# Cross attention: rows and dots turn in another PSUM bank, statistics and query spreading move in the engines' order

### What does this kernel compute?

```python
x = x + _L0_xattn_ref(_layernorm(x), ctx_1024, ctx_1024, ...)
# _L0_xattn_ref
q = heads(query @ Wq.T + bq) * (1.0 / math.sqrt(D))
k = heads(key @ Wk.T + bk)
v = heads(value @ Wv.T + bv)
attn = jax.nn.softmax(jnp.einsum('bhqd,bhkd->bhqk', q, k), axis=-1)
out = jnp.einsum('bhqk,bhkd->bhqd', attn, v)
x_out = out @ Wo.T + bo
# of the linear attention that follows, each core needs the largest key feature of all rows:
stab = jnp.max(jnp.einsum('bhnd,md->bhnm', k * d ** -0.25, proj))
```

### What does the change do?

The output rows are turned in `ptrans` and not in `kbank[0]`, by a call that stands behind the sum of the values and not ahead of it. The dots of all but the last tiles go to `ptrans` instead of `kbank[1]`, and wait for the copy of the probabilities that lay there. Each piece of tile work waits for the bank that it uses. On VectorE the statistics, the sum of the heads and `split_q` change places. GpSimd spreads the high part of the queries as soon as it is rounded, and the low part later. Rounding and splitting of the later layer's weights move to other batches.

```diff
+        def dots_step(t, c):
+            return BPT * (t + 3) + 1 + c
+        def dots_area(t, c):
+            return ptrans if dots_step(t, c) < BATCHES else kbank[1]
+        def turned_o_area(t):
+            return ptrans[:, 0:DIM].rearrange("p (c t) -> p c t", c=CH) if BPT * (t + 1) < BATCHES else tile_area[0]
...
         def is_weight_step(n):
-            return n % BPT == 1 and FIRST_WEIGHT_TILE <= n // BPT < FIRST_WEIGHT_TILE + QHEADS
-        WQK_STEP = FIRST_WEIGHT_TILE * BPT + 1
+            return n % BPT == 0 and FIRST_WEIGHT_TILE <= n // BPT < FIRST_WEIGHT_TILE + QHEADS
+        WQK_STEP = FIRST_WEIGHT_TILE * BPT
...
 (GpSimd, spread_q: high part only)
-                    pool.wait_ge(q_split, t + 1)
+                    pool.wait_ge(q_rounded, t + 1)
 (GpSimd, the low part in spread_q_lo, and the order within a step)
+                if projects_q(n - 1) > 0:
+                    spread_q(projects_q(n - 1), 0)
+                if norms_at(t, b - 1, 2):
+                    refine_rstd(1 + t, slice(t + EARLY, t + EARLY + 1), norm_kinds(t))
+                if projects_q(n - 2) > 0:
+                    spread_q_lo(projects_q(n - 2), 1)
                 if n + 3 < BATCHES:
                     split_ctx(n + 3)
+                if projects_q(n - 1) > 0:
+                    spread_q_lo(projects_q(n - 1), 0)
+                    spread_q(projects_q(n - 1), 1)
...
-                if norms_at(t, b, 2):
-                    refine_rstd(1 + t, slice(t + EARLY, t + EARLY + 1), norm_kinds(t))
-                if projects_q(n) > 0:
-                    spread_q(projects_q(n), 0)
-                if projects_q(n - 1) > 0:
-                    spread_q(projects_q(n - 1), 1)
...
 (VectorE, behind copy_probsT(n - 1) and find_max(n))
+                if projects_q(n - 1) > 0:
+                    split_q(projects_q(n - 1))
...
+                if 0 < n <= BATCHES:
+                    sum_heads(n - 1)
+                if n + 2 < BATCHES:
+                    split_k(n + 2, 0)
+                    split_k(n + 2, 1)
+                if b == 0 and is_tile(t - 1):
+                    divide(t - 1)
                 if b == 2 and is_tile(t + EARLY):
                     find_stats([t + EARLY], 0, t + EARLY)
                 if b == 2 and is_tile(t - 1):
                     find_stats([t - 1], 1, t + EARLY)
-                if 0 < n <= BATCHES:
-                    sum_heads(n - 1)
                 if norms_at(t, b, 2):
                     find_moments(...); guess_rstd(...)
-                if n + 2 < BATCHES:
-                    split_k(n + 2, 0)
-                    split_k(n + 2, 1)
-                if b == 0 and is_tile(t - 1):
-                    divide(t - 1)
-                if projects_q(n) > 0:
-                    split_q(projects_q(n))
...
 (TensorE)
             def make_dots(t, c):
+                if dots_step(t, c) < BATCHES:
+                    pe.wait_ge(pT_copied[1], dots_step(t, c) + 1)
+                else:
+                    pe.wait_ge(dots_reduced, CH * other(t) + c)
...
+            def wait_turns(n, t, b):
+                pe.wait_ge(pT_copied[1], n)      # n == 0: last_copied
+                if b == 1 and is_tile(t - 1):
+                    pe.wait_ge(oT_copied, t)
+                if b == 2 and is_other(t - 3):
+                    pe.wait_ge(dots_reduced, CH * other(t - 3) + 1)
+                if b == 3 and is_other(t - 3):
+                    pe.wait_ge(dots_reduced, CH * other(t - 3) + 2)
+            def turn_o(t):
+                if BPT * (t + 1) < BATCHES:
+                    pe.wait_ge(pT_copied[1], BPT * (t + 1) + 1)
+                else:
+                    pe.wait_ge(k_split[0], BATCHES)
+                turn(turned_o_area(t), o_rows, o_divided, t + 1, o_turned)
             def tile_work(n, t, b):
-                for c in range(CH):
-                    pe.wait_ge(k_split[c], min(n + 3, BATCHES))
+                free = min(n + 3, BATCHES)
...
-                if b == 0:
-                    if is_tile(t - 1):
-                        turn(tile_area[0], o_rows, o_divided, t, o_turned)
+            def turn_rows(n, t, b):
+                if b == 0 and is_tile(t - 1):
+                    turn_o(t - 1)
...
                 if 0 < n <= BATCHES:
                     sum_values(n - 1)
+                if 0 < n <= LAST:
+                    turn_rows(n - 1, (n - 1) // BPT, (n - 1) % BPT)
```

More of the change, by code:

```diff
@@ L367, in spread_q, with spread_q_lo @@
                                             head_mask.unsqueeze(1).unsqueeze(3).to_broadcast(wide), ALU.mult)
+            def spread_q_lo(t, c):
+                if c == 0:
+                    pool.wait_ge(q_split, t + 1)
+                wide = [P, BPT, GROUP_HEADS, SEQ]
                 for half in range(2):
@@ L403, in _ @@
                 spread_q(0, c)
+                spread_q_lo(0, c)
             split_ctx(2)
             for n, t, b in tile_steps():
+                if projects_q(n - 1) > 0:
[4 more added lines that the diff above has]
+                    spread_q_lo(projects_q(n - 2), 1)
                 if n + 3 < BATCHES:
                     split_ctx(n + 3)
+                if projects_q(n - 1) > 0:
+                    spread_q_lo(projects_q(n - 1), 0)
+                    spread_q(projects_q(n - 1), 1)
                 if b == 0 and is_tile(t - 1):
@@ L430, in _ @@
                     nc.gpsimd.tensor_tensor(g.x[:, own], g.x[:, own], g.la_bo_rows[:, :], ALU.add)
-                if is_weight_step(n - WEIGHT_LEAD):
-                    h = weight_head(n - WEIGHT_LEAD)
+                if is_weight_step(n - 1 - WEIGHT_LEAD):
+                    h = weight_head(n - 1 - WEIGHT_LEAD)
                     pool.wait_ge(g.wv_rounded, h + 1)
                     nc.gpsimd.tensor_tensor(g.wv_lo[:, h], g.wv_raw[:, h], g.wv_hi[:, h].bitcast(F32), ALU.subtract).then_inc(g.wv_split[h % 2], 1)
-                if n == WQK_STEP:
+                if n == WQK_STEP + 1:
                     pool.wait_ge(g.wqk_rounded, 1)
@@ L454, in copy_oT @@
                 for c in range(CH):
-                    ins = nc.scalar.activation(oT[:, c], tile_area[0][:, c], ACT.Identity, bias=bv[:, c:c + 1])
+                    ins = nc.scalar.activation(oT[:, c], turned_o_area(t)[:, c], ACT.Identity, bias=bv[:, c:c + 1])
                 ins.then_inc(oT_copied, 1)
@@ L680, in reduce_dots @@
                 dve.wait_ge(dots_ready, k + 1)
-                nc.vector.tensor_reduce(g.dots_max[:, k:k + 1], kbank[1][:, :], AX_X, ALU.max).then_inc(dots_reduced, 1)
+                nc.vector.tensor_reduce(g.dots_max[:, k:k + 1], dots_area(t, c)[:, :], AX_X, ALU.max).then_inc(dots_reduced, 1)
             def scale_own_bias():
@@ L905, in make_dots @@
                         pe.wait_ge(lk_proj_split, 1)
+                if dots_step(t, c) < BATCHES:
+                    pe.wait_ge(pT_copied[1], dots_step(t, c) + 1)
+                else:
+                    pe.wait_ge(dots_reduced, CH * other(t) + c)
                 for k, (row, proj) in enumerate(((lk_hi, lk_proj_hi), (lk_hi, lk_proj_lo), (lk_lo, lk_proj_hi))):
-                    ins = nc.tensor.matmul(kbank[1][:, :], row[:, c], proj[:, :], start=(k == 0), stop=(k == 2))
+                    ins = nc.tensor.matmul(dots_area(t, c)[:, :], row[:, c], proj[:, :], start=(k == 0), stop=(k == 2))
                 ins.then_inc(dots_ready, 1)
@@ L915, in wait_tile_area @@
                     pe.wait_ge(q_copied, projects_q(n) + 1)
-                if b == 1:
-                    if is_tile(t - 1):
[L918 to L928, removed]
@@ L929, in wait_tile_area @@
-                if b == 0:
-                    if is_other(t - 2):
-                        pe.wait_ge(ynT_copied, other(t - 2) + 1)
+                if b == 2 and is_tile(t - 1):
+                    pe.wait_ge(x_updated, t)
+                if b == 3 and is_other(t - 2):
+                    pe.wait_ge(lk_split, other(t - 2) + 1)
+                if b == 0 and is_other(t - 2):
+                    pe.wait_ge(ynT_copied, other(t - 2) + 1)
+            def wait_turns(n, t, b):
+                if n == 0:
+                    pe.wait_ge(last_copied, 1)
+                else:
[6 more added lines that the diff above has]
+                    pe.wait_ge(dots_reduced, CH * other(t - 3) + 2)
@@ L933, in tile_work @@
+            def turn_o(t):
+                if BPT * (t + 1) < BATCHES:
+                    pe.wait_ge(pT_copied[1], BPT * (t + 1) + 1)
+                else:
+                    pe.wait_ge(k_split[0], BATCHES)
+                turn(turned_o_area(t), o_rows, o_divided, t + 1, o_turned)
             def tile_work(n, t, b):
-                for c in range(CH):
-                    pe.wait_ge(k_split[c], min(n + 3, BATCHES))
+                free = min(n + 3, BATCHES)
                 if turns_xn(n + 1) > 0:
+                    pe.wait_ge(k_split[1], free)
@@ L946, in tile_work @@
                     if is_tile(t - 1):
```

(3 more changed lines are left out.)

### Where does the old version spend its time?

The page is one execution under the profiler, slowest core; times in us unless marked ns, Lnnn a source line. Parts: engine busy times, 40 slices in busy tenths (PEclk is TensorE's granted clock), DMA queues, the critical chain, the costliest instruction groups (busy, mean ns, idle before and its releaser), DMA issues. The chain is left out here.

```text
span 852.1 us, 15692 instructions; the slowest of 8 cores (831.0 to 852.1 us)
## 1 busy us (share of the span) xinstructions
PE 756.8 (89%) x5635; PEld 713.8 (84%) x5635; DVE 590.9 (69%) x1099; ACT 471.0 (55%) x1008; POOL 433.2 (51%) x588
## 2 busy tenths in 40 slices
PE   2989999999999999998999999979587889999886
PEld 2979998899989989988898989977476788988865
DVE  2657677686676786876767677644466999888853
ACT  3667766766657667665575747633124445636420
POOL 4674575474572754745647374423104637666330
PEclk9899999999989999999898989998899989989988
DMA  5332243232323222122111213100035215332000
GB/s 142 101 81 68 55 85 67 53 84 53 89 42 93 70 67 67 46 60 57 43 50 43 62 42 48 21 13 2 0 125 174 100 50 173 100 125 75 1 1 12
DMA packets 43943, 56.21 MB, mean 66 GB/s; under 512 B 17430, under 2 KB 29402, under 8 KB 43868
## 3 DMA queue, kind: packets, MB, share of 16 engines
q1 hardware_dynamic: 43868, 55.22, 24.4%
HBM read 52.63 MB, written 0.33 MB: 62 GB/s over the span
## 5 line engine op out<-in xcount | busy, mean ns | idle before, releaser
L638 DVE SCALAR_TENSOR_TENSOR xa_kT<-xa_kbank,xa_bk,xa_kT 64x258 fp32r<-64x258 f32 x256 | 124.4, 486 | 62.4 <-ACT xa_kT L492 58.2
L897 PEld LDWEIGHTS xa_vbank<-xa_v,xa_probsT 128*128 128x128 f32 x1024 | 126.2, 201 | 18.0 <-issue 17.6
L897 PE MATMUL xa_vbank<-xa_v,xa_probsT 128*128 128x68 f32 x1024 | 131.1, 284 | 11.4 <-DVE xa_probsT L648 11.3
L356 POOL TENSOR_TENSOR xa_ctx_lo<-xa_ctx_ring,xa_ctx_hi 128x516 fp32r<-128x516 f32 x64 | 83.6, 1306 | 79.6 <-ACT xa_ctx_hi L476 79.6
L492 ACT ACTIVATE xa_kT<-xa_kbank,xa_bk 128x516 fp32r<-128x516 f32 x128 | 88.6, 693 | 57.6 <-PE xa_kbank L852 55.8
L505 ACT ACTIVATE xa_probs<-xa_score,xa_neg_max 128x257 f32<-128x257 f32 x256 | 101.1, 487 | 16.9 <-DVE xa_neg_max L644 16.7
L366 POOL TENSOR_TENSOR xa_q_heads_twice<-xa_wk,xa_head_masks 128x512 fp32r<-128x512 f32 x64 | 65.3, 1042 | 68.9 <-DVE xa_q_lo L633 68.9
L852 PE MATMUL xa_kbank<-xa_ctx_hi,xa_wk_hi 128*128 128x258 f32 x256 | 83.1, 324 | 4.3 <-DVE xa_kT L638 3.5
L644 DVE TENSOR_REDUCE xa_neg_max<-xa_score 128x2 f32<-128x514 f32 x128 | 82.3, 683 | 4.3 <-PE xa_score L879 4.3
L379 POOL TENSOR_TENSOR xa_last_part<-xa_v_last_rows,xa_probs 128x272 f32<-128x272 f32 x64 | 42.0, 656 | 78.2 <-issue 61.9
L886 PE MATMUL xa_ptrans<-ident,xa_probs 128*128 128x128 f32 x512 | 78.0, 275 | 0.7 <-ACT xa_probsT L509 0.7
(11 more groups left out here) (308 smaller groups left out, 2062.9 us busy)
## 6 DMA issues: line engine op xcount, KB each, us to landing
xa_ctx_ring<-in_ctxT SPq DMA_DIRECT2D x64, 258.0 KB, 3.0
xa_v_last_rows<-v_last_dram SPq DMA_DIRECT2D x64, 136.0 KB, 3.8
mo_wv_raw<-in_mo_wv SPq DMA_DIRECT2D x16, 512.0 KB, 4.2
mo_wo_raw<-in_mo_wo SPq DMA_DIRECT2D x16, 512.0 KB, 4.3
xa_o_raw<-xa_o_sum SPq DMA_DIRECT2D x256, 8.5 KB, 1.8
mo_wqk_raw<-in_mo_wqk SPq DMA_DIRECT2D x4, 512.0 KB, 5.1
mo_wv_raw<-in_ff_w SPq DMA_DIRECT2D x4, 512.0 KB, 4.0
x<-in_x SPq DMA_DIRECT2D x14, 128.0 KB, 3.0
```

Source lines behind the costliest of these rows:

```text
L356: nc.gpsimd.tensor_tensor(ctx_lo[:, n % CTX_PARTS], ctx_ring[:, n % BPT], ctx_hi[:, n % CTX_PARTS].bitcast(F32), ALU.subtract).then_inc(ct ...
L638: ins = nc.vector.scalar_tensor_tensor(kT[group_rows[1 - half], n % 2, c, half], kbank[c][rows, 0:KEY_COLS], bk[rows, c:c + 1], kT[rows, n ...
L897: ins = nc.tensor.matmul(heads_out[:, gr].rearrange("p j d -> p (j d)"), probsT[:, gr // 2, 2 * kc + gr % 2], v[:, n % 2, kc, heads].rearr ...
```

### How long did it take before?

| | |
|---|---|
| time, median of 3 runs | 848.53 us (846.29 to 858.09) |
| the profiled execution, its time | 853.93 us |
| its span on the slowest core (4) | 852.1 us |
| cores 0 to 7, span | 831.0 to 852.1 us |
| mean granted TensorE clock, core 4 | 0.944 |
| TensorE busy (PE) | 756.8 us, 89% |
| VectorE busy (DVE) | 590.9 us, 69% |
| ScalarE busy (ACT) | 471.0 us, 55% |
| GpSimd busy (POOL) | 433.2 us, 51% |

### What did the forecast say?

The prediction took TensorE to bound the cross attention, where the change acts. A 25 us stall cost less 7 us saved gave +18 us on 848.5, so 866 us, range 848 to 880 us.

### Did it help?

The kernel now needs 4.3% more time.

The kernel became slower: 888.11 us (median of 4 runs, 880.35 to 889.31) against 847.45 us before (median of 4), a ratio of 1.043 with a 95% interval of 1.033 to 1.054. The profiled execution took 880.35 us; the other three took 887 to 889 us. Some executions of a kernel fall in a slower state at a lower clock; the ratios leave them out, the medians hold them (which moves none by over 1 us), and the 863.6 us further down are the median of the two fast executions of four.

The account below looks back on a forecast made before the run.

Parts of the forecast that it names:

- 7 us saved elsewhere: Mostly tiles where weight rounding leaves the second batch, and GpSimd's earlier spread in the first tile: 7 us saved.
- 25 us for the late turning: One batch of each tile: TensorE stalls 1.7 us after the rows' later turning; fifteen tiles make 25 us.
- ScalarE's copy of the turned rows starts 2.6 us later and all behind it queues: Tile shown: copy starts about 303.6 instead of 300.99; exponentials, K's roundings and the copy of turned probabilities queue behind.
- TensorE stalls at the second turning of the probabilities: Cross attention: ScalarE's probabilities copy ends 2.1 us later; TensorE, with 0.4 us of slack, stalls 1.7 us turning the second half.
- GpSimd's earlier spread saves in the first tile: First tile: GpSimd's earlier spread of the queries saves part of the 7 us; no size of its own.
- The way to the other side, 840 us by a shorter stall: Slack at that batch shrinks the stall to 0.3 us per tile (5 us), 13 of 20.6 us of waits go: 840 us.

### Why was the prediction wrong?

It said slower by 18 us, 866 us with a range of 848 to 880 us; the time was 888.1 us, above the range. The direction held, and so did the main line of the mechanism. Two terms of the sum failed: the 7 us saved elsewhere, which came out as a loss of 3 us, and the 25 us for the late turning, which cost 37 to 38 us because a stall was priced at its own length and the clock at nothing. The place of the stall was wrong too.

The main cause of the loss is that the output rows are turned behind the sum over the values, in front of copies that ScalarE makes in fixed order: with the turning alone put back ahead of the sum the changed kernel took 851.4 us instead of 888.1, and with the late turning alone, in the new bank, the kernel before took 886.3 us instead of 848.4. (A tile has four batches. The rows are turned where the second begins, and the second and third are those that grew.)

- **ScalarE's copy of the turned rows starts 2.6 us later and all behind it queues: right.** In after ScalarE had been idle for 4.74 us when the rows were turned, where before it had been idle for 2.16 us. That is 2.6 us.
- **TensorE stalls at the second turning of the probabilities: wrong place.** The prediction passed over ScalarE's copy of the projected queries, which stands directly behind the rows' copy and frees the bank that the next projection of K needs. That wait, 1.2 us in each of 14 tiles, comes first and takes up most of the delay. With ScalarE's copy of the queries put ahead of that of the rows, and the rows still turned late, the time was 863.6 us, so this order alone is worth 24 of the 37 us. The stall then did move on to later places, and the second batch took 9.4 instead of 9.9 us.
- **1.7 us in each of 15 tiles, 25 us: the length of the stall came out right, in part by luck.** At full clock the second batch took 9.9 us with the late turning and 8.2 us without, all else equal. But most of it was a wait that the prediction did not have; with that wait out of the way, what was left on the path that it named came to 1.2 us (9.4 less 8.2).
- **7 us saved elsewhere: wrong, a failing term.** With the turning put back, the rest of the change came out even with the kernel before (ratio 1.003, 0.9995 to 1.0069), +3 us by the medians. It is a gain of 17 us less a loss of 20 us. The loss is the statistics behind K's split: they lengthened the third batch of the other tiles by 1 us, and putting them ahead again gave 13 us in the changed kernel and 20 us once the turning was back too (14 of the 20 us stand between the sums of batch 3 and of batch 63 in the profiled executions). The prediction had named that order and given it no price. The gain is what then remained against the kernel before; in it, the weights' new place and the old place of the statistics shortened the third batch of five tiles by 1.6 us (10.1 to 8.5). Of the 9.1 us of waits for the output rows that the prediction set out to save in part, 3.6 us lie in one wait behind the last batch, which is still there after the change.
- **GpSimd's earlier spread saves in the first tile: wrong.** From VectorE's sum of batch 0 to that of batch 3 took 30.7 us instead of 25.5 us (median of the cores). GpSimd finished the low part of the second tile's queries at 62.9 us instead of 61.5 us (core 0), TensorE waited for it, and half clock followed. The stretch took 30.5 us with GpSimd back in its old order and 30.7 us with the turning and the statistics back, so none of these alone makes it; `split_q` in its new, later place was not tested by itself.
- **The clock: missing, and with it the 25 us came out too small.** Fifteen stalls of 1.7 us are 25.5 us, but the late turning costs 37 to 38 us. The granted clock differs as well. The views below give busy time, granted clock, DMA share and GB/s of 60 to 560 us, core 0, first before, then after:

```profile
60.00:560.00 500.00, 472.82 (x3838) 0.98 0.23 59
```

```profile
60.00:560.00 500.00, 453.14 (x3557) 0.95 0.23 57
```

With the turning put back in after, and with the late turning alone in the kernel before:

```profile
60.00:560.00 500.00, 467.86 (x3836) 0.98 0.28 59
```

```profile
60.00:560.00 500.00, 454.15 (x3526) 0.94 0.22 57
```

These four traces have two levels in them, 2.4 and 1.2 GHz, so 0.95 over 500 us means 50 us at half clock and 0.98 means 20 us. Both kernels with the late turning have the low value, both without it the high one. Over all cores it is 0.95 or 0.96 in after and 0.92 to 0.95 in the kernel before with the late turning, against 0.97 or 0.98 in after with the turning put back and 0.96 to 0.99 in before. With only the statistics put back it stays at 0.95 or 0.96, with both put back it is 0.97 or 0.98.

What this costs can be counted in the second batches of tiles 5 to 14, 80 on all cores. In after 29 of them had a stretch at half clock, and these took 11.6 us in the mean instead of 9.9; with the turning put back it was 13, and 9.7 us instead of 8.2. In the kernel before with the late turning it was 41, and 11.8 us instead of 10.3; without it, 5. Over 15 tiles that makes the clock's part some 6 us in the changed kernel and 11 us in the kernel before, an estimate. It fits the profiled executions: from the sum of batch 3 to that of batch 63 the late turning took 31 and 38 us more (mean of the cores), where 25.5 us are the stalls. In the changed kernel, 6 us of the 37 between the medians lie outside this stretch or in executions without a trace, and stay open.

The length of the batch alone does not bring the clock down. With the queries copied first the second batch still took 9.4 us, but only 8 of the 80 had half clock in them, and the clock of 60 to 560 us was 0.97 or 0.98 on every core. So the low clock goes with the wait of K's projection for the query copy; that this wait makes it fall is inferred, not isolated.

- **The way to the other side, 840 us by a shorter stall:** it did not come about in the changed kernel. It needed the turning ahead of the sum and the statistics ahead of K's split, and then the time was 831.2 us.

### What carries over to other kernels?

A wait that a trace shows on the busiest engine may hold work that another engine's fixed list depends on. Before moving such work behind something, read the other engine's list from that point: here a turning of 0.4 us moved behind a sum of 2 us held back ScalarE's copies of the rows and of the queries and the exponentials behind them, in a step where the trace showed TensorE nearly without slack. Work on a second engine that fits into its wait should stay there; moved behind the wait it lengthens the path, as VectorE's statistics did, which had lain in its wait for the rounding of K and cost 13 to 20 us behind it. And a change of several parts that comes out slower may hold a gain: with the turning back ahead of the sum and the statistics back ahead of K's split, this one was 2.2% faster than the kernel before (831.2 us against 848.4; 1.5 to 2.8%).

### What did the runs show of the hardware?

A short stall can cost more than itself. The late turning lengthened a tile of some 33 us by 1.7 us, 1.2 us of it in one wait of TensorE, and the time at 1.2 GHz between 60 and 560 us went from about 20 to about 50 us. A second batch that took 9.9 us at full clock took 11.4 us where a stretch of low clock fell into it. With ScalarE's copy of the queries put ahead of that of the rows a tile was longer by 1.2 us and not by 1.7 us, without the wait, and the time at 1.2 GHz was 26 us (mean of the cores).

The clock can stay low while TensorE is busy again. The stretches of after, core 2, at the first change of tile:

```profile
50.00:54.00 4.00, 4.00 (x36) 1.00 0.03 7
54.00:58.00 4.00, 1.58 (x8) 0.85 0.41 103
58.00:62.00 4.00, 0.70 (x3) 0.50 0.00 0
62.00:66.00 4.00, 4.00 (x21) 0.50 0.00 0
66.00:70.00 4.00, 4.00 (x20) 0.50 0.05 9
```

and of before, core 2:

```profile
50.00:54.00 4.00, 2.71 (x23) 0.99 0.37 101
54.00:58.00 4.00, 4.00 (x24) 0.59 0.05 9
58.00:62.00 4.00, 2.59 (x23) 1.00 0.33 95
62.00:66.00 4.00, 4.00 (x37) 1.00 0.04 10
```

In after TensorE was busy for 2.28 of the 8 us up to 62 us, waiting for the spread queries, and it then worked at half clock for 8 us more: 21 and 20 matmuls in 4 us instead of 36 or 37. Before, it had waited less there (it was busy for 6.71 of the 8 us up to 58 us), and after a shorter stretch of half clock the clock was full again from 58 us. By the Trainium skill, page "TensorE: Matmul & The Clock Gate", section "What's actually happening", a clock gate ahead of the array is set by how busy TensorE has been of late; these rows agree, in that the clock fell after the wait.

A third level stands in two of the traces, those with the queries copied first and with GpSimd in its old order. On some cores (2, 3, 6 and 7 in the one, 6 and 7 in the other) the granted clock was 0.81 in stretches behind the cross attention, the first at 588 and 615 us. The other cores of the same executions did not have it, nor had any core in the other six traces. Core 2 and core 0 with the queries copied first:

```profile
590.00:618.00 28.00, 23.41 (x128) 0.81 0.00 1
```

```profile
590.00:618.00 28.00, 22.23 (x130) 0.94 0.00 1
```
